# Attention, mixture of experts, attention and waves on one core: the last chunk's end by halves of 256 tokens

### What is the reference?

```python
x = x + _L0_xattn_ref(_layernorm(x, axis=-1), ctx_1024, ctx_1024, ...)
x = x + _L0_ffn_ref(_layernorm(x, axis=-1), ...)
x = x + _L1_xattn_ref(_layernorm(x, axis=-1), ctx_1024, ctx_1024, ...)
x = x + _L1_ffn_ref(_layernorm(x, axis=-1), ...)

def _L1_xattn_ref(q_in, k_in, v_in, key_padding_mask, ...):
    ...
    attn = jax.nn.softmax(score, axis=-1)
    out = jnp.einsum('bhqk,bhkd->bhqd', attn, v).transpose(0, 2, 1, 3).reshape(bs, q_len, DIM)
    return out @ Wo + bo

def _L1_ffn_ref(x, theta, phi, theta_noise, phi_noise):
    real = jnp.einsum('bti,io->bto', x, jnp.cos(theta + theta_noise))
    imag = jnp.einsum('bti,io->bto', x, jnp.sin(phi + phi_noise))
    return jnp.sqrt(real * real + imag * imag)

def _layernorm(x, axis=-1, eps=1e-05):
    m = jnp.mean(x, axis=axis, keepdims=True)
    v = jnp.var(x, axis=axis, keepdims=True)
    return (x - m) / jnp.sqrt(v + eps)
```

### What does the change do?

In the second attention the last chunk's end goes by halves of 256 tokens. After the first half's addition its moments are taken (`last_moments`), ScalarE takes the square root of two variances, VectorE the reciprocal, and two tiles are normalised (`last_normalise`); only then comes the second half's addition. `last_turns` transposes 256 tokens over the whole width, and wave 0 is issued before the second half's transposes. Waves get the four banks of the attention's outputs, transposes the score banks. GpSimd makes the final additions of chunks 0 to 2, and no longer the last chunk's power.

```diff
--- before.py
+++ after.py
@@ -290,6 +290,8 @@
             added, power_ready, rooted, final_done, out_stored = (
                 sem(n) for n in ("added", "power_ready", "rooted", "final_done", "out_stored"))
             tail_step, tail_high, squared = (sem(n) for n in ("tail_step", "tail_high", "squared"))
+            early_final, tail_root, tail_scale, tail_normed, tail_turned, tail_low, tail_waved = (
+                sem(n) for n in ("early_final", "tail_root", "tail_scale", "tail_normed", "tail_turned", "tail_low", "tail_waved"))
 
         m_added, m_stat, m_var, m_rstd, m_xn, m_turned, m_copied, m_query, m_split, m_qstored = (
             sem(f"m_{n}") for n in ("added", "stat", "var", "rstd", "xn", "turned", "copied", "query", "split", "qstored"))
@@ -331,6 +333,14 @@
         def side_bank(name, c, i):
             u = unit_of(name, c, i)
             return outp[(u + 1) % 2][:, at[name, c, i] % 2, :] if u < UNITS else tailbank[at[name, c, i] % len(tailbank)]
+
+        def turn_bank(h):
+
+            return tailbank[(at["out", NC - 1, 0] + DH + h) % len(tailbank)]
+
+        def wave_bank(i):
+
+            return banks[:, 2 * S_RING + i, :]
 
         def packed(c, i):
 
@@ -617,12 +627,12 @@
                 sp.wait_ge(g.w0_loaded, 16)
             else:
                 for c in range(NC - 1):
-                    sp.wait_ge(final_done, c + 1)
+                    sp.wait_ge(early_final, c + 1)
                     sp.dma_start(g.out[c * CH:(c + 1) * CH, :].rearrange("(t p) d -> p t d", p=P),
                                  g.x[:, c * TPC:(c + 1) * TPC, :]).then_inc(out_stored, 16)
                 for i in range(TPC):
                     t = (NC - 1) * TPC + i
-                    sp.wait_ge(final_done, NC + i)
+                    sp.wait_ge(final_done, i + 1)
                     sp.dma_start(g.out[t * P:(t + 1) * P, :], g.x[:, t, :]).then_inc(out_stored, 16)
                 sp.wait_ge(out_stored, 16 * (NC - 1 + TPC))
 
@@ -768,8 +778,8 @@
                     scales(c - 1)
                     if first:
                         split_rows(c - 1)
-            scales(NC - 1)
             if first:
+                scales(NC - 1)
                 split_rows(NC - 1)
                 pool.wait_ge(g.slots_filled, 16 * (FILLS + 1))
             else:
@@ -777,6 +787,10 @@
                     pool.wait_ge(tile_gathered[i], 16 * 2)
                 for c in range(1, NC):
                     pool.wait_ge(gathered[c], 16 * GATHERS)
+                for c in range(NC - 1):
+                    tiles = slice(c * TPC, (c + 1) * TPC)
+                    pool.wait_ge(rooted, c + 1)
+                    nc.gpsimd.tensor_tensor(g.x[:, tiles, :], g.x[:, tiles, :], power[:, tiles, :], ALU.add).then_inc(early_final, 1)
 
 
         @block.scalar
@@ -905,14 +919,17 @@
                 c = NC - 1
                 for n in range(c):
                     root(n * TPC, (n + 1) * TPC)
-                for h in range(DH):
-                    act.wait_ge(side_done, at["xturn", c, h] + 1)
-                    nc.scalar.activation(xpT[:, 0, h, :], side_bank("xturn", c, h), ACT.Copy).then_inc(tail_high, 1)
+                for h in range(2):
+                    act.wait_ge(ovar_ready, c + h + 1)
+                    nc.scalar.activation(orstd[:, 2 * h:2 * h + 2], ovar[:, 2 * h:2 * h + 2], ACT.Sqrt).then_inc(tail_root, 1)
+                    act.wait_ge(tail_turned, h + 1)
+                    nc.scalar.activation(xpT[:, 0, :, h * D:(h + 1) * D], turn_bank(h).rearrange("p (d s) -> p d s", d=DH),
+                                         ACT.Copy).then_inc(tail_high, 1)
                 for i in range(TPC):
-                    act.wait_ge(side_done, at["wave", c, i] + 1)
+                    act.wait_ge(tail_waved, i + 1)
                     if i >= 2:
                         act.wait_ge(power_ready, c * TPC + i - 1)
-                    nc.scalar.activation(square[i % 2], side_bank("wave", c, i), ACT.Square).then_inc(squared, 1)
+                    nc.scalar.activation(square[i % 2], wave_bank(i), ACT.Square).then_inc(squared, 1)
                     if i:
                         root(c * TPC + i - 1, c * TPC + i)
                 root(NT - 1, NT)
@@ -1294,11 +1311,6 @@
                 dve.wait_ge(side_free, at["wave", c, i] + 1)
                 nc.vector.tensor_tensor(power[:, n, :], spread[:, 0:D], spread[:, D:2 * D], ALU.add).then_inc(power_ready, 1)
                 dve.wait_ge(power_ready, n + 1)
-
-            def final(c):
-                tiles = slice(c * TPC, (c + 1) * TPC)
-                dve.wait_ge(rooted, c + 1)
-                nc.vector.tensor_tensor(g.x[:, tiles, :], g.x[:, tiles, :], power[:, tiles, :], ALU.add).then_inc(final_done, 1)
 
             def claim_late():
 
@@ -1441,23 +1453,40 @@
                 dve.wait_ge(rooted, NC + i)
                 nc.vector.tensor_tensor(g.x[:, n, :], g.x[:, n, :], power[:, n, :], ALU.add).then_inc(final_done, 1)
 
+            def last_moments(h):
+                base = 2 * TPC * (NC - 1) + 4 * h
+                for n in range(2):
+                    dve.wait_ge(ostat_step, base + n + 1)
+                    nc.vector.bn_aggr(omv[:, 2 * h + n, :], ostats[:, 2 * h + n, :]).then_inc(ostat_step, 1)
+                dve.wait_ge(ostat_step, base + 4)
+                nc.vector.tensor_scalar_add(ovar[:, 2 * h:2 * h + 2], omv[:, 2 * h:2 * h + 2, 1], LN_EPS).then_inc(ovar_ready, 1)
+
+            def last_normalise(h):
+                dve.wait_ge(tail_root, h + 1)
+                nc.vector.reciprocal(oscale[:, 2 * h:2 * h + 2], orstd[:, 2 * h:2 * h + 2]).then_inc(tail_scale, 1)
+                dve.wait_ge(tail_scale, h + 1)
+                for i in (2 * h, 2 * h + 1):
+                    nc.vector.tensor_scalar(on[:, i, :], g.x[:, (NC - 1) * TPC + i, :], omv[:, i, 0:1], oscale[:, i:i + 1],
+                                            ALU.subtract, ALU.mult).then_inc(tail_normed, 1)
+
             def take_last_turned(h):
+                tokens = slice(h * D, (h + 1) * D)
                 dve.wait_ge(tail_high, h + 1)
-                nc.vector.tensor_tensor(xpT[:, 1, h, :], side_bank("xturn", NC - 1, h), xpT[:, 0, h, :], ALU.subtract).then_inc(side_free, 1)
+                nc.vector.tensor_tensor(xpT[:, 1, :, tokens], turn_bank(h).rearrange("p (d s) -> p d s", d=DH),
+                                        xpT[:, 0, :, tokens], ALU.subtract).then_inc(tail_low, 1)
 
 
             c = NC - 1
             if not first:
                 finish_halves()
                 add_projection(c, 0)
-                final(0)
+                last_moments(0)
+                last_normalise(0)
                 add_projection(c, 1)
-                out_moments(c)
-                final(1)
-                out_normalise(c)
-                for h in range(DH):
-                    take_last_turned(h)
-                final(2)
+                take_last_turned(0)
+                last_moments(1)
+                last_normalise(1)
+                take_last_turned(1)
                 last_waves()
                 return
             finish(UNITS - 1)
@@ -1844,8 +1873,38 @@
                                          g.w[0][:, DH + h // 4, part, (h % 4) * D:(h % 4 + 1) * D],
                                          start=(h == 0 and k == 0), stop=(h == HT - 1 and k == 2))
 
+            def last_turns(h):
+                pe.wait_ge(tail_normed, 2 * (h + 1))
+                for d in range(DH):
+                    for i in range(2):
+                        last = nc.tensor.transpose(turn_bank(h)[:, (2 * d + i) * P:(2 * d + i + 1) * P],
+                                                   on[:, 2 * h + i, d * P:(d + 1) * P], g.ident[:])
+                last.then_inc(tail_turned, 1)
+
+            def last_wave(i):
+                for h in range(DH):
+                    for k, (a, b) in enumerate(PRODUCTS):
+                        last = nc.tensor.matmul(wave_bank(i), xpT[:, b, h, i * P:(i + 1) * P], g.wave[:, a, h, :],
+                                                start=(h == 0 and k == 0), stop=(h == DH - 1 and k == len(PRODUCTS) - 1))
+                last.then_inc(tail_waved, 1)
+
             c = NC - 1
             hidden_ahead(0, 6)
+            if not first:
+                pe.wait_ge(side_free, sides_before(UNITS))
+                for i in range(DH):
+                    for n in range(2):
+                        for k in range(DH):
+                            project_out(c, i, n, k)
+                last_turns(0)
+                pe.wait_ge(tail_low, 1)
+                last_wave(0)
+                last_turns(1)
+                last_wave(1)
+                pe.wait_ge(tail_low, 2)
+                last_wave(2)
+                last_wave(3)
+                return
             for i in range(DH):
                 for n in range(2):
                     for k in range(DH):
@@ -1855,15 +1914,10 @@
             for h in range(DH):
```

(13 more changed lines are left out.)

### Where does the old version spend its time?

The page is one execution under the profiler, slowest core; times in us unless marked ns, Lnnn a source line. Parts: engine busy times, 40 slices in busy tenths (PEclk is TensorE's granted clock), DMA queues, the critical chain, the costliest instruction groups (busy, mean ns, idle before and its releaser), DMA issues. The chain is left out here.

```text
span 1291.3 us, 43625 instructions
## 1 busy us (share of the span) xinstructions
PE 1171.7 (91%) x17942; PEld 579.3 (45%) x17942; DVE 681.2 (53%) x1622; ACT 1038.0 (80%) x1482; POOL 174.3 (13%) x211
## 2 busy tenths in 40 slices
PE   8888898898898999999999999978989999998995
PEld 5322232232222356677999998742223223222222
DVE  5224757757646576554666666643335433333335
ACT  4599999999999854443666666549999999999992
POOL 5111211111010020333000010223220000000000
PEclk9999999999999999999999999989999999999997
DMA  7236735535637243211443454222120000010001
GB/s 200 63 122 200 257 100 161 180 100 160 204 99 223 88 125 101 95 61 50 118 134 112 117 152 131 73 81 80 41 61 10 24 23 2 20 27 3 2 3 65
DMA packets 106305, 124.94 MB, mean 97 GB/s; under 512 B 25091, under 2 KB 89310, under 8 KB 106142
## 3 DMA queue, kind: packets, MB, share of 16 engines
q1 hardware_dynamic: 89088, 85.95, 21.7%
q0 software_dynamic: 9328, 29.37, 7.2%
q10 hardware_dynamic: 7726, 7.26, 1.9%
HBM read 70.27 MB, written 46.95 MB: 91 GB/s over the span
## 5 line engine op out<-in xcount | busy, mean ns | idle before, releaser
L888 ACT ACTIVATE prob<-banks 128x1024 f32<-128x1024 f32 (+1 forms) x832 | 771.8, 1052 | 8.1 <-PE banks L1679 4.5
L1694 PE MATMUL banks<-prob,v 64*32 64x512 f32 x6656 | 442.6, 593 | 0.6 <-ACT prob L888 0.6
L1679 PE MATMUL banks<-zone,kst 52*32 52x512 f16 x6528 | 337.6, 385 | 85.5 <-ACT prob L888 79.8
L1679 PEld LDWEIGHTS banks<-zone,kst 52*32 52x32 f16 x6528 | 92.7, 89 | 493.8 <-ACT prob L888 479.0
L1694 PEld LDWEIGHTS banks<-prob,v 64*32 64x32 f32 x6656 | 118.7, 106 | 21.6 <-ACT prob L888 2.4
L2327 PE MATMUL banks<-xsT_d,w 128*128 128x128 f16 x1776 | 123.6, 219 | 2.1 <-issue 1.2
L2327 PEld LDWEIGHTS banks<-xsT_d,w 128*128 128x128 f16 x1776 | 108.6, 98 | 10.9 <-issue 7.7
L2338 PE MATMUL banks<-w,hh 128*128 128x256 f16 x592 | 107.0, 273 | 0.0
L2124 DVE TENSOR_TENSOR hl<-hid,hh 128x128 f16<-128x128 f32 x296 | 83.2, 291 | 30.4 <-ACT hh L2051 22.3
L2047 ACT ACTIVATE hid<-banks,b 128x128 f32<-128x128 f32 x222 | 74.5, 369 | 25.0 <-PE banks L2327 20.6
L2290 PE MATMUL banks<-w,hh 128*128 128x256 f16 x480 | 80.6, 276 | 2.0 <-DVE outb_d L2209 2.0
(11 more groups left out here) (275 smaller groups left out, 1285.2 us busy)
## 6 DMA issues: line engine op xcount, KB each, us to landing
weight_parts<-late SPq DMA_DIRECT2D x54, 256.0 KB, 3.8
w<-weight_parts POOLq DMA_DIRECT2D x24, 512.0 KB, 3.9
late<-in_L_ffn_W_r SPq DMA_DIRECT2D x43, 256.0 KB, 4.2
weight_parts<-more SPq DMA_DIRECT2D x26, 256.0 KB, 3.1
zone<-q_parts SPq DMA_DIRECT2D x180, 32.0 KB
slot_rows<-late POOLq DMA_DIRECT2D x14, 384.0 KB, 4.2
more<-in_L_ffn_W_r SPq DMA_DIRECT2D x21, 256.0 KB, 3.9
xs_d<-slot_rows ACTq DMA_DIRECT2D x39, 128.0 KB, 2.1
```

The source lines that it names most:

```text
L888: nc.scalar.activation(prob[0:m, t % P_RING, 2 * (n % 2):2 * (n % 2) + 2, :], score[G % S_RING][0:m, :, :], ACT.Exp, scale=0.25).then_inc( ...
L1679: last = nc.tensor.matmul(score[G % S_RING][j:j + wide, a, :], kst[stack, 2 * q + n % 2, t * P + j:t * P + j + wide], qst[stack, u % Q_RIN ...
L1694: last = nc.tensor.matmul(outp[u % 2][GROUP * j:GROUP * (j + 1), a, :], v[rows, t, u % NQ, j, :], prob[rows, (u * KT + t) % P_RING, j, :], ...
```

### What were the times without the change?

| | |
|---|---|
| median of 3 runs | 1292.52 us (1291.83 to 1295.73) |
| the profiled execution | 1293.05 us, span 1291.3 us, mean granted clock 0.987 |
| ScalarE's last exponential (line 888) ends | 1259.14 us from the span's start |
| VectorE's last final addition (line 1442) ends | 1289.15 us |

### Faster or slower?

New time over old: 0.9968, so close to no change.

The changed kernel took 1288.61 us (median of 12 runs, 1285.51 to 1291.20) beside 1291.98 us for the kernel before (12 runs): a ratio of 0.9968, with a 95% interval of 0.9956 to 0.9980. It is 0.3% faster, 3.4 us by the medians.

What follows compares the result with a forecast made beforehand. The end was taken as a serial chain of waits from GpSimd's root to the store. Starting 6.4 us earlier, returning about 1.0, with the clock rising midway, gains about 5.9: 1286.6 us, range 1284.2 to 1289.6.

Steps and rivals of the forecast that it cites:

- the additions on GpSimd lie off the path: Final additions of chunks 0 to 2: on GpSimd some 2.4 us each from 1261.5, ended before 1270, off the path.
- worst case: Strongest way to no gain: clock stays at 1.2 GHz and GpSimd's additions slow VectorE's chain by 1 us: 1290.1 us.
- the order: End of second attention: first 256 tokens go ahead, wave 0 near 1272.5 against 1278.92; 6.4 us earlier, about 1.0 returns.
- VectorE's addition ahead of the second projected pair: Of three 1.2 us additions leaving VectorE, only the one in front of the second addition was on the path.
- the clock: TensorE's end waves: clock falls in the gaps and rises midway, as in the waves before; a gain of about 5.9.
- The bounds of that sum: Last waves: all at 1.2 GHz end at 1283.8, a gain of 3.4; all at 2.4 GHz near 1279.2, gain 8.
- the root: Last chunk's inverse root: ScalarE's square root takes 0.3 instead of 1.91 us with its handoffs on GpSimd.

### Why was the prediction right in sign and range, and where its sum was wrong?

The prediction was 1286.6 us, a gain of 5.9 us. Measured were 1288.61 us, a gain of 3.4 us by the medians. Sign and range held, but two terms were off in opposite directions, and that the time fell into the range is partly luck: as an estimate from the rows below, without the 2.7 us that came unforeseen behind the first residual addition the kernel would have taken about 1291.3 us, above the range's end of 1289.6.

**The main cause.** The gain is that of the halves' order, less what GpSimd's additions take back. In the profiled executions the stretch from the first half's residual addition to the last wave matmul fell from 20.23 to 11.64 us, by 8.6. Of these, 5.4 us are the earlier start of the transposes (3.16 us behind that addition instead of 8.52), and 3.2 us are in transposes and waves, which ran at 2.4 GHz. The stretch ahead of it grew by 3.8 us: VectorE's two fused instructions (SCALAR_TENSOR_TENSOR) on the way to the first packed half took 1.74 and 2.44 us instead of 0.48 each, 3.2 us together, and the projection behind them 0.6 us more. With only the three additions put back on VectorE both instructions took 0.48 us, the end became 2.8 us shorter, and the kernel took 1285.75 us, a ratio to before of 0.9953 (0.9936 to 0.9970) against the change's 0.9968 (0.9956 to 0.9980). With only the three additions moved to GpSimd the kernel before became slower, 1.0030 (1.0017 to 1.0042). With only the halves' order, the additions on VectorE and the root on GpSimd as before, it took 1286.11 us, a ratio of 0.9944 (0.9926 to 0.9962). The intervals of both kernels with VectorE's additions overlap that of the change, so the times leave open how much putting them back gains on it; that the two fused instructions held it up is shown by the rows.

**Wrong: the additions on GpSimd lie off the path.** The prediction costed them at 2.4 us each, saw them end before 1270, and put the slowing of VectorE's chain beside them only into its worst case, at 1 us. Their duration was right (7.32 us for three), and nobody waits for their result in time. What was missed is that an engine can hold up another without any semaphore. A fused instruction that began at 1264.80, in the first GpSimd addition, ended just behind it; the next one was held through the second addition. It shows in no idle time: the profile writes it into VectorE's own duration.

The Trainium skill's page "SBUF — State Buffer", section "Who interferes with whom", says that VectorE and GpSimd share a pair of ports as an exclusive lock, taken by a VectorE instruction with two SBUF inputs against a GpSimd one that reads SBUF, or by one in a 2-port mode, and that the loser blocks until the other is done. The trace agrees: 0.48 became 1.74 and 2.44 us for the instructions with two SBUF inputs, and copies and additions from PSUM beside them stayed at 0.42. That page also names `tensor_scalar` among the operations that can contend, where its operands meet the conditions of a 2-port mode. A wait of that kind was seen: with GpSimd's additions started 5.2 us later, counted from the table load, the fused instructions were free, but a TENSOR_SCALAR on two elements took 2.30 instead of 0.17 us and the first two normalisations 2.27 instead of 0.74. That kernel took 1290.18 us. That they ran in a 2-port mode is shown by nothing but the wait.

**Right: the order.** Forecast was wave 0 at 5.6 us behind the first residual addition (1272.5 less 1266.93); it came 5.2 us behind (1278.18 less 1272.95), where it was 12.0 us before. The second half's copy and split lay partly under wave 1, and its transposes took 0.66 us between the waves, forecast at 1.0. One claim beside it was too high: that VectorE's addition ahead of the second projected pair cost its full 1.2 us. With it gone from the kernel before, the second residual addition came 2.07 instead of 2.52 us behind the first, as it then waited for the projection: 0.45 us.

**Mis-sized: the clock.** The prediction had it fall in the gaps and rise midway. In the changed kernel all transposes and waves of the end ran at the granted clock 1.00, or 2.4 GHz, behind gaps of 1.2 and 1.4 us; wave 0 took 1.47 us, and from wave 0's start to the last matmul's end it was 6.4 us, transposes included, where the prediction had 8.8 and the waves alone took 8.24 us before. With the 0.3 us by which wave 0 came earlier than forecast, that is why the stretch fell by 8.6 and not by 5.9. The bounds of that sum had a slip: 24 matmuls of 0.22 us and 1.0 us behind 1272.5 end at 1278.8 and not at 1279.2, a gain of 8.4 and not 8; the 5.9 is the middle of 3.4 and 8.4. The clock did not come with the order as such: with GpSimd's additions started later TensorE idled for 3.9 us, worked at 0.50 behind it, and wave 0 took 2.74 us. It did come in the changed kernel and in both kernels of that order with VectorE's additions. In the kernel before, 24 filler matmuls in the long gap held the clock for the transposes (1.09 us instead of 1.97), the first waves fell to 0.53 all the same, and the time can't be told from that of before (0.9993, 0.9981 to 1.0006).

**Right in sign, over-priced: the root.** The prediction had 0.3 instead of 1.91 us. ScalarE's square root took 0.27 us with its handoffs (0.20 of it the root), and 0.64 us passed from the start of the epsilon addition to the first normalisation. But GpSimd's power takes 0.70 us for two values, and its 1.91 us for four held a wait of some 0.9 us: one of VectorE's final additions had begun 0.17 us ahead of it, and with those additions gone the same power took 1.02 us. With the root back on GpSimd, in the kernel with VectorE's additions, 1286.11 us were measured beside 1285.75, no difference that can be told from none.

**What stays open.** Executions differ by some microseconds in work ahead of the end (the table load that opens it came between 1257.1 and 1261.4 us in seven traces), so a single span says little here. Slower executions tend to show a lower mean granted clock: in 28 runs of the kernel before the four fastest have 0.988 to 0.992, the four slowest 0.984 to 0.988. What lowers it was not looked into. With only the additions moved to GpSimd the medians show 4.1 us, the end of its profiled execution only 1.2 us. That execution had a clock of 0.988, where five of the other six had 0.984 or 0.985, so the others may have lacked the 1.1 us that its waves gained; no trace of them shows it.

### What carries over to other kernels?

Before moving work to GpSimd "because it is idle", list what VectorE does in those microseconds: not who waits for the result, but which VectorE instructions with two SBUF operands, or TENSOR_SCALAR from SBUF to SBUF, run beside it on the critical path. Here each waited for the rest of a GpSimd instruction of 2.35 to 2.53 us, 1.3 to 2.1 us at a time. It goes the other way too: a GpSimd instruction on the critical path waited 0.9 us for an addition of VectorE that could have come later. Look for it in durations: the same line with 0.48 and 2.44 us in one trace, without idle time.

In a tail with no other work, cutting the work into halves gains twice: the later half's preparation goes under the first half's matmuls, and the matmuls ran here at 2.4 GHz behind gaps of 1.2 and 1.4 us, where they ran at 1.2 GHz behind one of 3.9 us. Measure such a tail from a fixed event inside the trace, as the work ahead of it scattered here by more than the change was worth.

### What did the runs show of the hardware?

- GpSimd's addition of 128x1024 f32 took 2.35 to 2.53 us, VectorE's 1.2. Beside it, VectorE's instructions with an input in PSUM (0.42 and 0.69 us), its stream transposes (0.45), statistics (0.75 for two) and reciprocal (0.17) kept their durations; SCALAR_TENSOR_TENSOR and TENSOR_SCALAR on SBUF alone did not, the latter even on 128x2 elements (2.30 us instead of 0.17).
- A power on GpSimd took 0.70 us for 128x2 elements, behind 63 us of idleness as behind 3.3 us, and 1.01 to 1.04 us for the 128x4 `orstd` of the second attention. In two traces the last of these took 1.91 us, both times with an addition of VectorE with two SBUF inputs begun 0.17 us ahead of it; without that addition it took 1.02 us.
- The granted clock could stay at 1.00 through an idle stretch and be low in the work behind it: 1.00 over 1.6 us without a matmul, then 0.53, behind transposes of 1.09 us; and 1.00 over 5.1 us, then 0.53. In another trace it was 0.84 over 3.9 us, then 0.50. In the changed kernel gaps of 1.2 and 1.4 us with 0.66 us of transposes between them left it at 1.00, and with the root on GpSimd one of 1.7 us did. The length of the last gap alone doesn't tell which will happen.
